# Unused products of constants on TensorE in a linear-attention and mixture-of-experts kernel

## What was changed

TensorE gets products of a constant (the identity, float16, 128x128 weights by 256 columns) whose results nobody reads. They are issued in blocks of four, ten of them in the sequence of the first pairs (`warmh`, into `Y_BANK`) and eight at the end of the sequence (`warm`, into `WT_BANK`, after the inverse of the last pair); 32 more follow after the sequence, ahead of the wait for the second layer norm. `PLACES` is also written anew: steps of all pairs have other places in the sequence than before.

```diff
+WARM = 4
+WARM_NORMS = 32
...
 PLACES = {
...
-    ("siluk", 0): (16, 74, 191, 296, 462, 570, 707, 846), ("cap", 0): (17, 59, 93, 177, 344, 430, 604, 686),
...
+    ("gate", 3): (14,), ("warmh", 2): (15,), ("fill2", "q"): (16, 69, 186, 257, 427, 567, 685, 807),
+    ("siluk", 0): (17, 82, 200, 304, 473, 584, 717, 857), ("fill", "v0"): (18, 81, 199, 281, 432, 575, 695, 828),
+    ("cap", 0): (19, 66, 99, 183, 358, 450, 581, 758), ("evict", "q"): (20, 72, 192, 262, 431, 572, 692, 823),
...
+    ("warmh", 1): (26,), ("tap2", "q"): (27, 89, 201, 272, 440, 585, 706, 841),
...
+    ("warmh", 9): (36,), ("tap2", "v0"): (37, 100, 220, 296, 454, 597, 714, 852),
...
+    ("evict", "v1"): (49, 103, 228, 310, 456, 603, 733, 866), ("warmh", 3): (50,),
...
+    ("warmh", 5): (65,), ("mask", 1): (70, 172, 333, 410, 544, 668, 808, 927), ("warmh", 0): (71,),
...
+    ("warmh", 6): (101,), ("fill", "vt0"): (104, 123, 353, 378, 504, 638, 762, 894),
...
+    ("warmh", 8): (137,), ("t", 2): (138, 246, 372, 500, 631, 754, 868, 961),
...
+    ("warmh", 4): (142,), ("xe", 3): (144, 254, 381, 505, 637, 760, 876, 967),
...
+    ("warmh", 7): (182,), ("xe", 6): (185, 314, 435, 546, 690, 805, 928, 1001),
...
+    ("warm", 0): (1011,), ("warm", 1): (1016,), ("warm", 4): (1032,), ("warm", 3): (1037,), ("warm", 2): (1039,),
+    ("warm", 6): (1044,), ("warm", 7): (1052,), ("warm", 5): (1054,),
 }
...
-            run({"gate": gate, "fill": fill, "fill2": fill_rest, "kk": kk, "x": x_, "w": w_, "y0": first_guess, "y1": product, "y2": correction,
+            def idle_products(dst, count):
+                for _ in range(count):
+                    nc.tensor.matmul(dst[:, 0:2 * P], eye[:, 0], eye[:].rearrange("p m i -> p (m i)"), start=True, stop=True)
+
+            def warm_first(p, _):
+
+                pe.wait_ge(s_eye, 16)
+                pe.wait_ge(s_ga, 6)
+                idle_products(Y_BANK, WARM)
+
+            def warm_last(p, _):
+
+                need(pe, s_uup, NP - 1, 7, 7)
+                idle_products(WT_BANK, WARM)
+
+            run({"warmh": warm_first, "warm": warm_last, "gate": gate, "fill": fill, "fill2": fill_rest, "kk": kk, "x": x_, "w": w_, "y0": first_guess, "y1": product, "y2": correction,
                  "p": carried, "o": outputs, "o2": outputs_rest, "ss": square_sums, "proj": project, "proj2": project_rest})
 
 
+            idle_products(WT_BANK, WARM_NORMS)
             pe.wait_ge(s_ed, ED_LN)
```

More of the change, by code:

```diff
@@ L69 @@
 PLACES = {
-    ("gate", 0): (1,), ("fill", "k"): (2, 44, 161, 226, 381, 518, 659, 772), ("gate", 1): (3,),
-    ("fill2", "k"): (4, 47, 164, 233, 398, 535, 665, 777), ("gate", 2): (5,),
-    ("eye", 1): (6, 39, 252, 392, 514, 645, 800, 903), ("evict", "k"): (7, 55, 170, 239, 405, 542, 669, 783),
[4 rows of a table removed]
-    ("siluk", 0): (16, 74, 191, 296, 462, 570, 707, 846), ("cap", 0): (17, 59, 93, 177, 344, 430, 604, 686),
[5 rows of a table removed]
-    ("fill", "kn"): (28, 124, 264, 335, 486, 613, 739, 878), ("siluq", 0): (29, 117, 229, 313, 479, 608, 740, 857),
@@ L84 @@
-    ("tap2", "v0"): (30, 91, 211, 288, 444, 585, 706, 841), ("tap3", "v0"): (31, 94, 214, 292, 448, 588, 710, 845),
-    ("evict", "kn"): (32, 127, 270, 343, 492, 615, 750, 877), ("cap", 1): (33, 69, 107, 225, 377, 478, 618, 746),
-    ("nexp", 0): (34, 129, 274, 365, 498, 628, 760, 888), ("fill", "v1"): (35, 90, 206, 284, 436, 578, 712, 840),
[4 rows of a table removed]
-    ("eye", 0): (46, 49, 174, 400, 438, 537, 679, 811), ("mask", 0): (48, 145, 297, 382, 520, 642, 773, 901),
[3 rows of a table removed]
-    ("exb", 0): (58, 99, 163, 387, 429, 528, 790, 930), ("mask", 1): (62, 165, 323, 399, 536, 660, 793, 917),
[6 rows of a table removed]
@@ L102 @@
-    ("evict", "vt0"): (101, 115, 358, 376, 509, 643, 769, 907), ("rows", 0): (102, 103, 167, 397, 435, 531, 532, 533),
[3 rows of a table removed]
-    ("fill", "z"): (118, 144, 316, 454, 594, 703, 858, 952), ("cross", 1): (119, 217, 353, 403, 540, 662, 798, 920),
[28 rows of a table removed]
-    ("owts", 0): (315, 651, 654, 805, 909, 974, 975, 976), ("acc", 0): (317, 481, 622, 744, 876, 988, 1032, 1036),
+    ("gate", 0): (1,), ("fill", "k"): (2, 53, 169, 237, 393, 529, 667, 786), ("gate", 1): (3,),
+    ("fill2", "k"): (4, 56, 174, 244, 409, 543, 674, 791), ("eye", 1): (5, 38, 258, 395, 550, 662, 806, 916),
@@ new lines @@
+    ("fill", "q"): (6, 68, 177, 253, 424, 561, 678, 804), ("gate", 2): (7,),
+    ("evict", "k"): (8, 62, 179, 248, 416, 551, 681, 795), ("eye", 0): (9, 25, 184, 311, 433, 545, 689, 818),
[3 rows of a table added]
+    ("siluk", 0): (17, 82, 200, 304, 473, 584, 717, 857), ("fill", "v0"): (18, 81, 199, 281, 432, 575, 695, 828),
+    ("cap", 0): (19, 66, 99, 183, 358, 450, 581, 758), ("evict", "q"): (20, 72, 192, 262, 431, 572, 692, 823),
[6 rows of a table added]
+    ("evict", "kn"): (34, 133, 278, 356, 497, 628, 761, 887), ("qsq", 0): (35, 153, 342, 475, 736, 768, 889, 991),
@@ new lines @@
+    ("warmh", 9): (36,), ("tap2", "v0"): (37, 100, 220, 296, 454, 597, 714, 852),
+    ("tap3", "v0"): (39, 102, 224, 300, 459, 600, 718, 859), ("nexp", 0): (40, 139, 282, 364, 510, 642, 772, 898),
+    ("cap", 1): (41, 77, 119, 305, 379, 496, 627, 780), ("fill", "v1"): (42, 95, 214, 292, 446, 592, 723, 851),
+    ("norm", 0): (43, 143, 285, 375, 514, 646, 777, 901), ("fill2", "v1"): (44, 98, 221, 303, 451, 596, 729, 855),
+    ("exb", 0): (45, 106, 152, 400, 407, 558, 814, 935), ("norm", 1): (46, 145, 288, 392, 517, 649, 792, 910),
@@ new lines @@
+    ("exp", 0): (47, 96, 266, 383, 420, 513, 645, 902), ("kk", 0): (48, 151, 299, 385, 518, 651, 781, 906),
+    ("evict", "v1"): (49, 103, 228, 310, 456, 603, 733, 866), ("warmh", 3): (50,),
[5 rows of a table added]
+    ("warmh", 5): (65,), ("mask", 1): (70, 172, 333, 410, 544, 668, 808, 927), ("warmh", 0): (71,),
[5 rows of a table added]
+    ("warmh", 6): (101,), ("fill", "vt0"): (104, 123, 353, 378, 504, 638, 762, 894),
[34 rows of a table added]
+    ("owts", 0): (320, 568, 634, 750, 885, 986, 987, 988), ("acc", 0): (324, 492, 635, 774, 886, 1000, 1048, 1053),
+    ("warm", 0): (1011,), ("warm", 1): (1016,), ("warm", 4): (1032,), ("warm", 3): (1037,), ("warm", 2): (1039,),
```

## The computation

```python
x = x + _layernorm(attn(_layernorm(x), W_qkvz, W_ba, conv_w, dt_bias, A_log, norm_w, W_out))
x = x + _layernorm(ffn(_layernorm(x), sw1, sb1, sw2, sb2, rw1, rb1, rw2, rb2, router_w, router_b))

# attn, x of (4, 256, 256), 16 query/key heads, 32 value heads of 128
q, k, v, z, b, a = projections of x
q, k, v = silu(causal conv of 4 taps over tokens)
beta = sigmoid(b); g = -exp(A_log) * softplus(a + dt_bias)
M = strictly_lower(k_beta @ k.T * decay)
T = inverse(eye + M)
v_c = T @ v_beta; k_cumdecay = T @ (k_beta * exp(g))
...                       # states over the chunks, core = out of the recurrence
h = norm_w * rmsnorm(core) * silu(z)
out = h @ W_out

# ffn, 2 shared and 32 routed experts (256 -> 176 -> 256), the 6 best per token
gates = normed top 6 of softmax(x @ router_w + router_b)
out = mean over shared experts of relu(x @ w1 + b1) @ w2 + b2
out += sum over routed experts of gates * (relu(x @ w1 + b1) @ w2 + b2)
```

## Baseline

| what | value |
|---|---|
| time, median of 3 runs | 316.12 us (316.03 to 316.76) |
| time of the profiled execution | 316.22 us |
| its span, slowest core | 314.4 us |
| spans of the 8 cores | 308.5 to 314.4 us |
| TensorE busy, products | 271.5 us (86%) |
| VectorE busy | 208.6 us (66%) |
| ScalarE busy | 192.4 us (61%) |
| GpSimd busy | 150.3 us (48%) |

### Its profile

One profiled execution on the slowest core, in us unless ns is written; L12 is line 12 of the kernel. 1 busy time (PEld: TensorE's weight loads), 2 busy tenths in 40 slices (PEclk: granted clock), 3 DMA queues, 4 the chain that ended last, 5 costly groups with the idle time before them and its releaser, 6 DMA issues.

```text
span 314.4 us, 7016 instructions; the slowest of 8 cores (308.5 to 314.4 us)
## 1 busy us (share of the span) xinstructions
PE 271.5 (86%) x2605; PEld 227.6 (72%) x2605; DVE 208.6 (66%) x460; ACT 192.4 (61%) x350; POOL 150.3 (48%) x172
## 2 busy tenths in 40 slices
PE   1877858879999999999999999999897663999994
PEld 0756646757887897888878778887776543999882
DVE  2396771598988689879878787998754224333802
ACT  2375686775885977968996997688553542222000
POOL 1119691575364966975894658483184310000000
PEclk9999687989999999999999999999999997899999
DMA  5955023891102846654097192702204991064000
GB/s 125 335 154 198 2 68 107 294 271 34 35 1 94 277 64 162 188 162 102 31 290 177 34 277 103 184 35 28 77 7 163 319 288 79 1 166 138 2 0 17
DMA packets 12297, 39.99 MB, mean 127 GB/s; under 512 B 2404, under 2 KB 7016, under 8 KB 10728
## 3 DMA queue, kind: packets, MB, share of 16 engines
q1 hardware_dynamic: 12264, 39.55, 43.0%
HBM read 39.36 MB, written 0.18 MB: 126 GB/s over the span
## 4 chain that ended last, share of the span: by engine, by line
PE 48%; ACT 7%; DVE 4%; issue 4%; POOL 4%; POOLq 0%; DVEq 0%
PE fill L560 8%; PE y_bank L772 6%; PE products L756 4%; PE products L731 3%; PE x_bank L613 2%; PE products L708 2%; PE wt_bank L643 2%; PE x_bank L636 2%; PE products L710 2%; PE wt_bank L756 2%; PE x_bank L756 2%; PE r_bank L690 2%; PE products L602 1%; PE r_bank L672 1%; PE products L717 1%
## 5 line engine op out<-in xcount | busy, mean ns | idle before, releaser
L560 PE MATMUL fill<-xT,wt 128*128 128x256 f32 (+2 forms) x384 | 80.9, 354 | 1.3 <-DVE sil L1067 1.3
L560 PEld LDWEIGHTS fill<-xT,wt 128*128 128x128 f32 x384 | 62.5, 205 | 8.5 <-DVE sil L1067 2.1
L1067 DVE SCALAR_TENSOR_TENSOR sil<-fill,cw,sil 128x255 f32<-128x255 f32 (+1 forms) x144 | 58.7, 472 | 5.8 <-ACT sil L823 5.6
L1111 DVE CAST_PREDICATED t<-levm,x_bank 128x512 f16<-128x512 uint8 x48 | 34.0, 708 | 19.6 <-PE x_bank L636 16.9
L1335 POOL TENSOR_SCALAR ex<-grow,za 128x128 f32<-128x128 f32 x56 | 39.5, 723 | 1.9 <-DMA grow<-rowsc 0.8
L1122 DVE CAST_PREDICATED u<-levm,wt_bank 128x512 f16<-128x512 uint8 x48 | 33.8, 704 | 9.0 <-PE wt_bank L643 9.0
L930 ACT ACTIVATE x<-x_bank 128x512 f16<-128x512 f32 x40 | 23.9, 597 | 15.5 <-PE x_bank L613 15.3
L823 ACT ACTIVATE sil<-fill,cw 128x256 f32<-128x256 f32 x48 | 20.4, 475 | 9.6 <-PE fill L560 9.2
L613 PEld LDWEIGHTS x_bank<-t,n 128*128 128x128 f16 x384 | 17.3, 99 | 10.9 <-DVE t L1111 6.7
L613 PE MATMUL x_bank<-t,n 128*128 128x64 f16 x384 | 19.7, 195 | 3.9 <-DVE t L1111 3.8
L1319 POOL TENSOR_TENSOR nl<-nt,n 128x512 f16<-128x512 f32 x16 | 18.9, 1186 | 3.9 <-ACT n L918 3.9
(11 more groups left out here) (194 smaller groups left out, 616.3 us busy)
## 6 DMA issues: line engine op xcount, KB each, us to landing
wt<-wqkvz SPq DMA_DIRECT2D x7, 1536.0 KB, 8.8
w1s<-w SPq DMA_DIRECT2D x7, 768.0 KB, 11.0
wo<-wout SPq DMA_DIRECT2D x8, 512.0 KB, 6.1
grow<-rowsc SPq DMA_DIRECT2D x7, 512.0 KB, 5.4
wt<-w SPq DMA_DIRECT2D x1, 3072.0 KB, 13.1
t<-eye SPq DMA_DIRECT2D x12, 128.0 KB, 6.4
u<-eye SPq DMA_DIRECT2D x12, 128.0 KB, 2.8
sil<-w SPq DMA_DIRECT2D x1, 1536.0 KB, 18.4
```

Source lines behind the costliest of these rows:

```text
L560: mm = nc.tensor.matmul(dst[:, at_col:at_col + TOK - first], w[:, c, s, kt], xT[:, kt, first:TOK], start=(kt == 0), stop=(kt == KT - 1))
L1067: nc.vector.scalar_tensor_tensor(out=dst, in0=src, scalar=c, in1=dst, op0=ALU.mult, op1=ALU.add).then_inc(s_tap, 1)
L1111: nc.vector.copy_predicated(halves(t16[:, p % 2], n)[:, :, :, 0], by4(2 * n, n), packed(X_BANK, n)).then_inc(s_tup, 1)
```

## Expected

TensorE was taken to set the pace, so its low-clock stretches counted: 316.1 - 2.0 (gap) - 4.5 (front) + 1.0 (front's delays) + 0.3 (tail) = 310.9 us, range 307.5 to 314.5.

## Measured

Run time went down by 1.5%.

The changed kernel takes 311.19 us (median of 4 runs, 310.69 to 312.30) against 316.07 us before (four runs): a ratio of 0.9846, with a 95% interval of 0.9812 to 0.9880. That is 4.9 us less. Medians, here and in the experiments, leave out runs in the slower of two states, in which the cores of a die show a lower clock than the others (three of 21 of the kernel before, one of ten with the new order alone, one of four without the tail's blocks).

The account below looks back on a forecast made before the run.

Parts of the forecast that it names:

- The front: Ten blocks of four products, mostly in TensorE's waits: 4.5 us gained from low clock on slow cores, 1.0 us paid.
- The gap of the layer norms: Between projection and expert products: added products fill TensorE's 4.5 us idle and keep its clock up, 2.0 us gained.
- The tail: Eight blocks at the end of the sequence: cost nothing to 0.5 us, clock already full; 0.3 us added.
- The new order: All steps newly ordered, TensorE full in the middle: no sign given, two us of spread.

## Afterwards

### Why the prediction came out as it did

The forecast was 310.9 us, with a range of 307.5 to 314.5, and 311.19 us was measured. The main cause was seen rightly: TensorE's clock. It was half as fast in stretches of the front and behind the layer norms, behind the front TensorE has hardly a wait in which to win time back (125.8 of 130 us busy from 100 to 230 us), and the unused products keep the clock up: the mean granted clocks of the eight cores lay between 0.961 and 0.988 before and between 0.988 and 0.997 after. With the new order alone, and none of the products, the kernel took 316.55 us, 1.0027 times the time of before; with all the products put into the old order it took 312.10 us. So the products are the cause, and the order by itself brings nothing; whether it adds something once the products are in can't be told apart.

- **The front** was put at 4.5 us gained and 1.0 us paid, 3.5 in all. Without its ten blocks the changed kernel took 314.32 us, so they are worth about 3.1 us. The gain and the price were not measured apart, and that their difference came so near is in part luck: the 4.5 was cut down from the 5.9 us between the slowest core before and the quickest, whose mean clock was 0.988, as if the clock made all of it. Another core with 0.988 ended 1.9 us after the quickest; by 26 us its TensorE had been busy for 14.60 us, that of the quickest for 16.34. The forecast that blocks this short may leave a dip on some core held: four of eight kept one, and the slowest, at a clock of 0.50 from 44 to 50 us, came out 2.0 us further behind a core without it. A price is not clearly seen: the two cores without a dip in the front before ended their projection at 253.5 and 255.4 us, the four without one after the change at 254.3 to 255.6 us, on average 0.5 us later; the ranges overlap, and the blocks and the new order are together in it.
- **The gap of the layer norms** was put at 2.0 us. From the end of the projection to the end of the span it took 54.9 us before and 52.6 after: 2.3 us. The 28 expert products went from 4.83 to 3.21 us, 1.6 us where the forecast had 1.7; the transposes and router products ahead gave 0.7 us where it had 0.3. The forecast counted the last two blocks of the tail among the products of the gap, and they turned out to be needed: with 32 products alone in the old order the clock fell all the same on seven cores, and the time was 314.93 us, a gain that can't be told from none (ratio 0.9946 to 1.0017). A gap filled but for its last microsecond was saved on four of 16 cores, one filled to its end on all 32.
- **The tail is the step that failed.** The forecast said that its eight blocks would cost nothing to 0.5 us, because the clock is full there already, and added 0.3 us to the time for them. In the kernel before the clock was full there on all eight cores, and in the old order it stayed so without any block in the tail. It is not full there of itself in the new order: without the eight blocks the clock fell between 230 and 252 us on one of eight cores with no unused products at all, and in a second series, on another chip, on four of eight (a mean of 0.92) with 32 products in the gap and on two with 40. With the blocks in place it fell there on no core. Two of the eight blocks end up in the gap and are needed there: without the eight, five cores paid again behind the layer norms and the kernel took 314.29 us, against 311.72 us with 40 products in the gap beside it. That the blocks cost time was not seen; what the other six are worth was not measured by itself. Whether the new order lets the clock fall, or the other chip had a part in it, stays open.
- **The new order** was given no sign and a spread of two us. By itself it is 0.9 us slower (1.0001 to 1.0052), within that spread.

These differences, +0.9 for the order, -2.2 for tail and gap and -3.1 for the front, follow one another from kernel to kernel, so that their sum of -4.5 us is 311.19 - 315.67 whatever the single ones are; it is no check on them. The 4.9 us at the top differ from it because the kernel before took 316.07 us in that series.

The Trainium skill (TensorE: Matmul & The Clock Gate, "Part 1: The HAM clock gate") says that the low clock is the default state and that activity releases it. The traces agree for the gap of the layer norms: of the 28 expert products behind an idle gap each took 0.17 us on average, and behind a full one 0.11. The same section of the Trainium skill says that the number of slow products varies from run to run of one kernel. Here the eight cores of one run differ too, with mean clocks of 0.961 to 0.988 before the change.

### What to carry to other kernels

When cores that do the same work end at different times, look at their granted clocks stretch by stretch before anything else: here the quickest core, at 0.988, ended 5.9 us ahead of the slowest, at 0.961. The clock need not be all of it: another core at 0.988 ended only 4.0 us ahead. Products of constants on TensorE, put into the waits ahead of a stretch that TensorE bounds, can hold the clock at 0.11 us each (256 columns). Here they had to reach to the end of the wait: with 1.0 us left idle the products behind it were slow on 12 of 16 cores, with eight products more on none of 32. On one core, held against itself in two kernels that differ by these eight, the part from the projection on was 1.7 us shorter. Judge each place by all cores, since one core's trace shows only the dips that it happened to get.

### What was not expected of the hardware

- The clock can fall after the wait is over. With 32 products in the gap TensorE idled 1.0 us and then 0.46 us, and the granted clock was 1.00 until 264 us; it dropped when the expert products were already running, and the first 28 took 4.83 us as if the gap had been left empty.
- The same steps behind a wait of the same length lost the clock on one core and not on another of the same run: behind 1.97 us four products took 1.12 us on the slowest core, behind 1.96 us they took 0.66 us on one that kept its clock.
- A stretch lost its clock under a new order of the same work that had not lost it in the traces of the old. The tail, 230 to 252 us, had 1.00 on all eight cores in three kernels of the old order; with the new one and no unused products there it fell on one, two and four of eight cores in three kernels. The two and the four are of a second series on another chip, without a kernel of the old order beside them.
